# Building a placement matrix and its weighted copy with per-column VectorE scalar instructions

**Profiler page.** The page is one execution under the profiler, slowest core; times in us unless marked ns, Lnnn a source line. Parts: engine busy times, 40 slices in busy tenths (PEclk is TensorE's granted clock), DMA queues, the critical chain, the costliest instruction groups (busy, mean ns, idle before and its releaser), DMA issues.

```text
span 356.7 us, 9583 instructions
## 1 busy us (share of the span) xinstructions
PE 306.9 (86%) x3338; PEld 245.1 (69%) x3338; DVE 277.2 (78%) x961; ACT 170.4 (48%) x466; POOL 95.9 (27%) x55
## 2 busy tenths in 40 slices
PE   0585798998859998899969996999969997999886
PEld 0454187656747786678856885878847886788775
DVE  3536984998698969797899879796899669964475
ACT  1243067247524763177425853367327742543443
POOL 7123442623242316033142406131322424000000
PEclk9998599999989999899999999899999999999999
DMA  7400000000000000000000000000000000000000
GB/s 239 144 3 1 0 2 2 1 2 2 2 1 3 2 3 16 2 0 0 0 15 0 0 0 15 0 0 0 5 9 4 2 0 17 2 3 16 1 8 24
DMA packets 4748, 4.83 MB, mean 14 GB/s; under 512 B 224, under 2 KB 4448, under 8 KB 4592
## 3 DMA queue, kind: packets, MB, share of 16 engines
q1 hardware_dynamic: 4720, 4.46, 4.1%
HBM read 3.41 MB, written 1.05 MB: 12 GB/s over the span
## 4 chain that ended last, share of the span: by engine, by line
PE 56%; DVE 22%; issue 15%; ACT 3%; DMA 1%; DVEq 1%; POOL 1%; SPq 0%; POOLq 0%; ACTq 0%
PE bank L1186 13%; PE bank L1288 7%; PE bank L1311 7%; PE bank L1253 5%; DVE ke L538 4%; DVE kf L558 4%; PE bank L1134 4%; PE bank L1173 3%; PE bank L1156 2%; DVE sg L514 2%; PE bank L1143 2%; PE bank L1267 1%; PE bank L1107 1%; DMA cst<-early_dram 1%; PE bank L1247 1%
## 5 line engine op out<-in xcount | busy, mean ns | idle before, releaser
L1186 PE MATMUL bank<-qx,kf 128*8 128x64 f32 (+4 forms) x720 | 66.7, 238 | 0.8 <-DVE kf L558 0.4
L1186 PEld LDWEIGHTS bank<-qx,kf 128*8 128x8 f32 (+4 forms) x720 | 56.1, 137 | 10.1 <-issue 2.0
L779 POOL TENSOR_TENSOR qx<-qd,cst 128x3072 f32<-128x3072 f32 x8 | 44.0, 5497 | 66.7 <-DVE qd L531 57.9
L558 DVE TENSOR_TENSOR kf<-kf,cp 128x24 f32<-128x24 f32 (+14 forms) x120 | 57.5, 479 | 1.7
L538 DVE TENSOR_TENSOR ke<-ke,dec 128x48 f32<-128x48 f32 (+6 forms) x56 | 49.8, 890 | 0.0
L905 ACT ACTIVATE scores<-bank 128x512 f32<-128x512 f32 x48 | 28.8, 599 | 38.3 <-PE bank L1186 38.3
L505 DVE SCALAR_TENSOR_TENSOR acc<-bank,ew,acc 128x128 f32<-128x128 f32 x112 | 34.0, 345 | 14.4 <-PE bank L1311 13.4
L1311 PEld LDWEIGHTS bank<-wts,hid 128*128 128x128 f32 x256 | 37.3, 191 | 5.2 <-ACT hid L912 2.0
L1311 PE MATMUL bank<-wts,hid 128*128 128x128 f32 x256 | 39.4, 276 | 0.5
L1288 PE MATMUL bank<-xmT,wts 128*128 128x256 f32 x112 | 36.4, 410 | 0.2 <-DVE acc L505 0.2
L912 ACT ACTIVATE hid<-bank,wts 128x256 f32<-128x256 f32 x64 | 30.4, 475 | 9.0 <-PE bank L1288 9.0
(11 more groups left out here) (163 smaller groups left out, 591.0 us busy)
## 6 DMA issues: line engine op xcount, KB each, us to landing
wts<-late_dram SPq DMA_DIRECT2D x1, 1677.5 KB, 8.7
x_sb<-x_dram SPq DMA_DIRECT2D x1, 896.0 KB, 11.2
out_dram<-acc SPq DMA_DIRECT2D x7, 128.0 KB, 1.8
cst<-early_dram SPq DMA_DIRECT2D x1, 438.0 KB, 4.5
x_sb<-x_dram SPq DMA_DIRECT2D x1, 128.0 KB, 2.1
b<-b_dram SPq DMA_DIRECT2D x1, 128.0 KB, 4.6
out_dram<-acc_last SPq DMA_DIRECT2D x1, 128.0 KB, 1.8
dw<-decay_dram SPq DMA_DIRECT2D x1, 60.0 KB, 3.4
```

What stands on the lines that cost most here:

```text
L558: v.tensor_tensor(kf_i[:, i, :, 0:C * i], kf_i[:, i - 1, :, 0:C * i], cp_end[:, :, i].unsqueeze(2).to_broadcast([P, NP, C * i]), ALU.mult) ...
L779: g.tensor_tensor(qx[:], qd_b.unsqueeze(2).to_broadcast([P, N, UH, C]), head_of.unsqueeze(1).unsqueeze(3).to_broadcast([P, N, UH, C]), ALU ...
L1186: s = mm(SCORES[half][0:C * i, at:at + UH * C], kf_i[:, i - 1, p, 0:C * i], qx[:, p * NB + i].rearrange("p u c -> p (u c)"), start=(i == N ...
```

**Timings so far.**

| | before |
|---|---|
| median of 3 runs | 360.42 us (358.65 to 367.83) |
| the profiled execution's own time | 358.65 us |
| span of the profiled execution | 356.7 us |
| PE, matmuls, busy | 306.9 us (86%) |
| DVE busy | 277.2 us (78%), 961 instructions |
| ACT busy | 170.4 us (48%) |
| POOL busy | 95.9 us (27%), 55 instructions |
| chain that ended last | PE 56%, DVE 22%, issue 15%, ACT 3% |

**Reference program.**

```python
probs = softmax(x @ w_gate)                 # (8, 256, 4)
rw, sel = top_k(probs, 2)                   # each token goes to two memories
rw = rw / rw.sum(-1, keepdims=True)
# each memory takes the last 128 tokens that chose it:
tx = tokens of memory m, in order           # "dispatch"
o_mem = gla(tx @ w_q, tx @ w_k, tx @ w_v, decay)
o_rout = sum over the two memories of rw * o_mem at the token's place   # "combine"
```

**Patch.** The comparison that writes `keep` becomes eight VectorE `tensor_scalar` instructions, one for each token half and memory, with `key` as a per-partition scalar. `keepw` is no longer made from `keep` on GpSimd but by eight further VectorE instructions, each a comparison and a multiplication by the per-partition scalar `rwf`. The waits are moved with them: the one of GpSimd on the transposes of the previous `keepw` now stands on VectorE.

```diff
@@ semaphore steps
-        DVE_STEPS = (*norm, gate, route, within, sigmoid, chain, cross_s, head, x1_done, pick, acc_done)
-        POOL_STEPS = (places, softplus, spread, silu)
+        DVE_STEPS = (*norm, gate, route, places, within, sigmoid, chain, cross_s, head, x1_done, pick, acc_done)
+        POOL_STEPS = (softplus, spread, silu)
@@ choose(b), VectorE
-                dve.wait_ge(*places.before(b, "keepw"))
                 v.tensor_tensor(rwf[:], hotw[:, :, 0, :], hotw[:, :, 1, :], ALU.add).then_inc(gate.sem, 1)
@@ place(b), VectorE
-                dve.wait_ge(*gate.after(b, "sel"))
+                dve.wait_ge(*gate.after(b, "rwf"))
...
                 dve.wait_ge(*route.after(b, "key"))
                 dve.wait_ge(*gather_mm.before(b, "tx"))
-                dve.wait_ge(*places.before(b, "keepw"))
-                v.tensor_tensor(keep[:].rearrange("p t m s -> p (t m) s"), iota.unsqueeze(1).to_broadcast([P, T * M, P]),
-                                key[:].rearrange("p t m -> p (t m)").unsqueeze(2).to_broadcast([P, T * M, P]),
-                                ALU.is_equal).then_inc(route.sem, 1)
+                for t in range(T):
+                    for m in range(M):
+                        s = v.tensor_scalar(keep[:, t, m, :], iota, key[:, t, m:m + 1], None, ALU.is_equal)
+                s.then_inc(route.sem, 1)
+                yield
+                dve.wait_ge(*turn_mm.before(b, "t1"))
+                for t in range(T):
+                    for m in range(M):
+                        s = v.tensor_scalar(keepw[:, t, m, :], iota, key[:, t, m:m + 1], rwf[:, t, m:m + 1],
+                                            ALU.is_equal, ALU.mult)
+                s.then_inc(places.sem, 1)
                 yield
@@ GpSimd
-            def route_weights(b):
-
-                pool.wait_ge(*route.after(b, "keep"))
-                pool.wait_ge(*turn_mm.before(b, "t1"))
-                g.tensor_tensor(keepw[:].rearrange("p t m s -> p (t m) s"), keep[:].rearrange("p t m s -> p (t m) s"),
-                                rwf[:].rearrange("p t m -> p (t m)").unsqueeze(2).to_broadcast([P, T * M, P]),
-                                ALU.mult).then_inc(places.sem, 1)
@@ GpSimd, prologue and iteration
-                route_weights(0)
...
-                if following:
-                    route_weights(b + 1)
```

**After the run.** The edit cost 4.4% of the run time.

| | before | after |
|---|---|---|
| median of 12 executions | 366.15 us (358.65 to 369.62) | 375.59 us (373.91 to 377.30) |
| the profiled execution's own time | 358.65 us | 375.97 us |
| span | 356.7 us | 374.1 us |
| mean granted TensorE clock in the span | 0.971 | 0.954 |
| DVE busy | 277.2 us | 286.1 us |

The ratio is 1.044 (95% interval 1.041 to 1.047): slower.

The account below looks back on a forecast made before the run. TensorE and VectorE were taken to run neck and neck; 0.9 us in each of six batches (5.4) plus 1 us of prologue made +6 us on the profiled 358.65, or 5 on the median: 365 us, range 359 to 370.

Parts of the forecast that it names:

- A delay on VectorE reaches TensorE nearly whole: Last chain products of a batch: TensorE idles 0.25 us on VectorE's kf, so VectorE delay at iteration start passes nearly whole.
- VectorE gets about 1.5 us more work per batch: VectorE, each batch: 4.1 us for sixteen added instructions, minus 1.2 for the old comparison and 1.4 given back by GpSimd's product.
- 0.9 us of it reach the end in each of six batches: Loop batches: of +1.5 us on VectorE, 0.9 us reaches the end, as TensorE and VectorE have small slack elsewhere.
- The sum: 5.4 us for six batches and 1 us for the prologue: Whole kernel: 5.4 us from six loop batches plus 1 us from the prologue, taken as +6 us on the profiled 358.65.
- The prologue costs 1 us: Prologue: GpSimd's product cost nothing visible there, so the change gives another 1 us.
- The other side, overlapping comparisons 0.14 us apart: VectorE's short comparisons overlap better, sixteen take 2.2 us, VectorE gains 0.4 us per batch, about 357 us; no separate chance given.

**Why the prediction was wrong.**

The forecast was 365 us, 6 us more, with a range of 359 to 370; the kernel took 375.6, and the profiled execution 17.4 us more of span than before. The main cause has two parts of about equal size.

First, apart from the clock, TensorE runs later by about 1 us in each of seven batches: 7 x 1.05 = 7.3 us. The weighted copy on VectorE stands ahead of the head sums of the output, ScalarE waits for these in its fixed order before it empties a projection, and TensorE waits for that: 1.05 us in each of batches 3 to 7. In batch 2 the late head sums reach TensorE through the normalised output (a wait of 2.3 instead of 1.1 us). In batch 1 two short GpSimd products now run beside two VectorE steps and hold them up by 1.06 us.

Second, TensorE's clock now falls to half once in every batch from the second on, which it did in only some before: 6.2 us (4.7 in three batches, 1.5 after the last qx, the GpSimd product from which the batches are counted), and 0.9 us more in the prologue.

The rest is 1.6 us in the prologue at full clock, and 1.2 us by which the weights came later in this execution (10.2 us from issue to landing instead of 8.7), which the change does not touch.

- *A delay on VectorE reaches TensorE nearly whole, since TensorE stood idle 0.25 us for kf.* The row was misread: it is idle time of the weight load alone. TensorE's products ran on there without a gap, from 198.71 us for 1.98, the next at 200.62.
- *VectorE gets about 1.5 us more work per batch.* Nearly right. Eight comparisons took 1.66 us, eight with a multiplication 2.14, 3.8 in all against 4.1 estimated. The old comparison (1.23) and the time that GpSimd's product had held up a kf step (1.39) went. That is 1.2 us, and a 0.23 us wait for TensorE's transposes.
- *0.9 us of it reach the end in each of six batches.* The size came out, in part by luck: 0.9 to 1.2 us in the batches whose clock did not change, and 1.04 between two kernels whose loops both kept the full clock. The path was another. The forecast looked at the steps on kf, VectorE's input of the last products, which held TensorE no more than before but for 0.2 us; it was the head sums. With the same sixteen instructions but the weighted copy moved behind the head sums, TensorE's wait of 0.98 us was gone. There were also seven such batches, not six.
- *The sum: 5.4 us for six batches and 1 us for the prologue, nothing else.* This is the step that failed. It took each batch as its old time plus a delay and put the clock at nothing. But the kernel before had full batches of two kinds in plain view, 38.4 us at a granted clock of 1.00 and 40.05 at 0.96, and nothing was said of which kind the change would make. After, every full batch was of the slower kind, at 41.0 to 41.2 us. Products that fill TensorE's 2.9 us wait brought the full batches to a clock of 1.00 and the changed kernel from 375.59 to 367.55 us, with the wait for the projection as long as before.
- *The prologue costs 1 us.* Mis-sized. From the placement keys to the first qx it took 19.7 instead of 17.2 us, 2.5 more. Of these, 1.6 had come up by the second batch's token norm: 1.0 for the weighted copy, which stands ahead of that batch's statistics (with it alone on VectorE this stretch grew by 1.0), and 0.6 for the split comparison (1.84 instead of 1.22 us there). The other 0.9 is clock. In the run with only the copy moved, whose prologue has the same instructions, the projections took 2.4 us instead of 3.6 and the first qx came 18.8 us behind the keys.
- *The other side, overlapping comparisons 0.14 us apart.* They were about 0.20 us apart without a multiplication and 0.26 with one.

With both cures, the copy moved and the wait filled, the changed kernel took 358.87 us, 16.7 less than without. The kernel before with its wait filled took 355.43. So the two parts together account for nearly all of the loss, and what is left between these two lies in the prologue, part of it at half clock, and in batch 1.

The Trainium skill, in "TensorE: Matmul & The Clock Gate", section HAM oscillation — how this bites in real kernels, describes a loop in which a DMA wait of TensorE in every pass throws the clock back each time, at a cost of half of the throttled time. The trace of the changed kernel agrees as to the fall in every batch, here behind a wait for VectorE. The one of the kernel before does not: of three equal waits of 2.96 to 2.97 us, one was followed by half clock and two were not.

What stays open is why every batch of the changed kernel loses the clock, and why the batches settle at 41.0 us. The length of a batch alone does not explain it. With only the copy moved, a batch has as little to wait for as before the change (38.2 us at full clock, as the run with both cures shows), yet every full batch lost the clock, three of the four for about twice as long (0.92), and two of them took 41.0 to 41.1 us. There TensorE's wait for the expert weights was also longer, 3.30 us. No run changed that wait, or the length of a batch, by itself.

**What to carry to other kernels.**

Work moved to an engine that is not the bottleneck must be followed to the next result that another engine waits for in order, here the head sums through ScalarE to TensorE; its place in the list decided more than its length. Work taken off an engine also lets what stood behind it start earlier, here two GpSimd products beside VectorE steps that they slow. Where the profile of the kernel before shows the same loop pass in two lengths with two granted clocks, the forecast needs a term for the clock: ask whether a delay will make every pass lose it. If TensorE waits 3 us in each pass, a few idle products there are a cheap test, and here they paid in both kernels.

**What the runs showed of the hardware.**

- A full batch of the kernel before took 38.43 us at a granted clock of 1.00 and 40.05 at 0.96. With TensorE's wait filled by six products no full batch lost the clock, in either kernel, and the kernel before took 355.43 us.
- Waits of TensorE of 2.96 to 2.97 us were followed by half clock in one batch of the kernel before and by full clock in two.
- Eight comparisons of 128 elements with one scalar per row follow each other about 0.20 us apart (281 ns each); with two scalars, and a second operation, 0.26 us (344 ns). Eight of the first kind cost 1.66 us where one instruction of 1024 elements cost 1.23.
- A GpSimd product of 2 us held up one VectorE step by 1.4 us; without it the step took 333 instead of 1727 ns. Two shorter ones, of 0.74 and 0.84 us, held up one step of two inputs each by 0.53 us.
